# The last stage of a two-layer graph network kernel as explicit periods, with one product fewer per message tile

**Profile.** One profiled execution on the slowest core, in us unless ns is written; L12 is line 12 of the kernel. 1 busy time (PEld: TensorE's weight loads), 2 busy tenths in 40 slices (PEclk: granted clock), 3 DMA queues, 4 the chain that ended last, 5 costly groups with the idle time before them and its releaser, 6 DMA issues. The chain is left out here.

```text
span 2719.3 us, 52666 instructions
## 1 busy us (share of the span) xinstructions
PE 2334.9 (86%) x13118; PEld 1673.9 (62%) x13118; DVE 2087.4 (77%) x6459; ACT 1679.2 (62%) x3410; POOL 1586.7 (58%) x1382
## 2 busy tenths in 40 slices
PE   0899898989898989898982899999599999999994
PEld 0566565656566656565651888888466666666663
DVE  1898898888988888889883888887267767667674
ACT  0787887788878878788770666667233433334332
POOL 3655555555555656565640566666466666666664
PEclk9999999999999999999995999999799999999997
DMA  5555555555555555555561667776455555555562
GB/s 165 164 172 165 158 173 160 165 157 170 162 162 162 169 155 169 156 171 160 164 131 48 186 218 228 230 232 211 140 144 167 167 161 180 163 173 173 165 179 68
DMA packets 278289, 451.71 MB, mean 166 GB/s; under 512 B 92050, under 2 KB 108120, under 8 KB 278018
## 3 DMA queue, kind: packets, MB, share of 16 engines
q1 hardware_dynamic: 200162, 311.98, 38.4%
q0 software_dynamic: 49280, 73.66, 11.2%
q10 hardware_dynamic: 28800, 65.55, 6.7%
HBM read 293.82 MB, written 171.76 MB: 171 GB/s over the span
## 5 line engine op out<-in xcount | busy, mean ns | idle before, releaser
L573 POOL TENSOR_TENSOR r<-q,half 128x4 f32<-128x4 f32 x100 | 102.3, 1023 | 367.9 <-DVE q L947 367.9
L547 POOL DMA_INDIRECT xg<-in_x,sidx x208 | 236.9, 1139 | 100.7 <-issue 61.5
L1166 POOL DMA_INDIRECT x<-x1d,tidx x200 | 224.9, 1125 | 90.8 <-issue 70.0
L1496 POOL DMA_INDIRECT out_rows<-od,tidx x200 | 236.3, 1181 | 66.1 <-issue 66.1
L547 POOL DMA_INDIRECT xg<-in_x,didx x208 | 222.5, 1070 | 56.8 <-issue 56.8
L1480 POOL DMA_INDIRECT xg<-x,sidx x208 | 206.4, 992 | 71.3 <-issue 62.2
L599 PE MATMUL banks<-r,w_sb 80*96 80x512 f32 (+1 forms) x500 | 240.4, 594 | 0.3 <-DVE p_s L813 0.3
L1590 ACT ACTIVATE agg<-banks 128x192 f32<-128x192 f32 x200 | 65.2, 326 | 253.4 <-PE banks L1562 253.4
L743 ACT ACTIVATE x1n<-xn,shift,r 128x160 f32<-128x160 f32 x400 | 175.4, 509 | 61.5 <-ACT outn L775 32.7
L1514 PE MATMUL banks<-hid,w_sb 128*128 128x512 f32 (+1 forms) x400 | 194.5, 599 | 1.2 <-DVE n_s L1626 0.8
L612 PE MATMUL banks<-id_sb,z 128*96 128x128 f32 (+1 forms) x600 | 92.8, 316 | 107.9 <-DVE h_sb L894 55.0
(11 more groups left out here) (235 smaller groups left out, 7462.0 us busy)
## 6 DMA issues: line engine op xcount, KB each, us to landing
ybc<-edge_rows SPq DMA_DIRECT2D x250, 192.0 KB, 5.1
ybc<-edge_rows SPq DMA_DIRECT2D x150, 256.0 KB, 4.1
xn<-in_x SPq DMA_DIRECT2D x100, 320.0 KB, 3.9
x<-x1n ACTq DMA_DIRECT2D x100, 320.0 KB, 3.6
out_rows<-outn ACTq DMA_DIRECT2D x100, 320.0 KB, 2.2
dline<-dst_line SPq DMA_DIRECT2D x100, 256.0 KB
self_rows<-selfo SPq DMA_DIRECT2D x50, 384.0 KB, 2.3
selfo<-self_rows SPq DMA_DIRECT2D x50, 384.0 KB, 3.5
```

Of the source, the lines that this page charges most:

```text
L547: pool.indirect_dma_start(out=xg[u][:, side * TG + t, :], out_offset=None, in_=x, in_offset=bass.IndirectOffsetOnAxis(ap=idx[:, t:t + 1], ...
L1166: pool.indirect_dma_start(out=x1, in_=x1d[u][:, t, :], in_offset=None, out_offset=bass.IndirectOffsetOnAxis(ap=tidx[u][:, t:t + 1], axis=0 ...
L1496: pool.indirect_dma_start(out=out, in_=od[u][:, t, :], in_offset=None, out_offset=bass.IndirectOffsetOnAxis(ap=tidx[u][:, t:t + 1], axis=0 ...
```

**Timings so far.**

| | before |
|---|---|
| time, median of 3 runs | 2730.42 us (2721.75 to 2731.03) |
| the profiled execution: its time, its span | 2721.1 us, 2719.3 us |
| busy share of the span: PE, PEld, DVE, ACT, POOL | 86%, 62%, 77%, 62%, 58% |
| mean share of the DMA engines, last stage from 2300 to 2500 us | 0.57 |
| granted TensorE clock over the span | 0.965 of full speed |
| edge groups of the last stage, first to last start of its first layer on the embedding | 50, from 1946.9 to 2669.3 us |

**Task.**

```python
def _L1_gnn_ref(node_features, edge_sh, edge_embed, W1_s, W1_v, fc_w1, fc_b1, fc_w2, fc_b2, W2_s, W2_v, Wsc_s, Wsc_v, edge_index):
    s = node_features[:, :MUL0]                                   # MUL0 = 64
    v = node_features[:, MUL0:].reshape(n, MUL1, 3)               # MUL1 = 32
    xs = s @ W1_s / np.sqrt(MUL0)
    xv = jnp.einsum('nmc,mk->nkc', v, W1_v) / np.sqrt(MUL1)
    src, dst = (edge_index[0], edge_index[1])
    sh0 = edge_sh[:, 0]
    sh1 = edge_sh[:, 1:4]
    w = jax.nn.silu(edge_embed @ fc_w1 + fc_b1) @ fc_w2 + fc_b2
    ...
    xs_e = xs[src]
    xv_e = xv[src]
    m0_a = w_ss * xs_e * sh0[:, None]
    m1_a = (w_sv * xs_e)[:, :, None] * sh1[:, None, :]
    m1_b = w_vs[:, :, None] * xv_e * sh0[:, None, None]
    m0_b = w_vv * jnp.einsum('emc,ec->em', xv_e, sh1) / np.sqrt(3.0)
    msg = jnp.concatenate([m0_a, m0_b, m1_a.reshape(-1, MUL0 * 3), m1_b.reshape(-1, MUL1 * 3)], axis=1)
    agg = jax.ops.segment_sum(msg, dst, num_segments=n) / np.sqrt(AVG_DEG)
    agg_s = agg[:, :96]
    agg_v = agg[:, 96:].reshape(n, 96, 3)
    out_s = agg_s @ W2_s / np.sqrt(96.0)
    out_v = jnp.einsum('nmc,mk->nkc', agg_v, W2_v) / np.sqrt(96.0)
    out_s = out_s + s @ Wsc_s / np.sqrt(MUL0)
    out_v = out_v + jnp.einsum('nmc,mk->nkc', v, Wsc_v) / np.sqrt(MUL1)
    scalars = jax.nn.silu(out_s[:, :MUL0])
    gates = jax.nn.silu(out_s[:, MUL0:MUL0 + MUL1])
    ...
    return node_features + feats
...
x = _layernorm(x + _L1_gnn_ref(x, edge_attr_4, edge_attr_8, ..., edge_index), axis=-1)
```

**Patch.** The last stage moves from `staggered` to `halves`. Each engine has a list of parts for one period; each part works for the group that is so many periods behind (0 to 6), so seven groups are in flight. The front of the edge work has one set of four PSUM banks for all groups, the messages have two banks, the running sums two. The transfers for the broadcast edge attributes are three per group and no longer four. One fused operand `m_s` takes the place of `m_s01` and `m_s23`: its odd columns carry the scalar part times y0, its even ones the scalar part times one. Its product writes 96 scalar columns and 32 columns that are not yet multiplied by the direction; ScalarE evicts the 96 scalar columns, and VectorE forms the outer product of the 32 with the three direction components (loaded once for all edges, `y_all`), and adds the vector columns to it.

```diff
-    ("l1_xs", 128, 128), ("l1_xv", 96, 96), ("fc1", 128, 128), ("fc2_s01", 128, 128), ("fc2_s23", 128, 128),
+    ("l1_xs", 128, 128), ("l1_xv", 96, 96), ("fc1", 128, 128), ("fc2_s", 128, 128),
     ("fc2_vs", 128, 96), ("fc2_vv", 128, 96),
-    ("l1_s01", 128, 128), ("l1_s23", 128, 64), ("l1_vs", 96, 96), ("l1_vv", 96, 96),
+    ("l1_s", 128, 128), ("l1_vs", 96, 96), ("l1_vv", 96, 96),
...
+            INDEX, GATHER, EDGE, NODE, SUM, SCALE, SCATTER = range(7)
...
+front = [psum[b] for b in range(4)]
+msg_tiles = psum_all[:, 4 * 512:6 * 512].rearrange("p (t f) -> p t f", t=TG)
+VEC0 = 96 + CV
...
-            for n, (row, rows, rep) in enumerate(((Y0, 2, 64), (YX + 1, 2, 64), (Y0, 1, 96), (YX, 3, 32))):
...
+        for n, (row, rows, rep) in enumerate(((ONE, 2, 64), (Y0, 1, 96), (YX, 3, 32))):
...
+        at(GATHER, gather)
+        at(SUM, root)
+        at(SCATTER, scatter)
...
-            job(i, u, 1, ["hid_sb"], W("fc2_s01"), hid[u][:], "w_s01")
-            job(i, u, 2, [], W("fc2_s23"), hid[u][:], "w_s23")
-        if k == 4:
-            job(i, u, 3, ["q_s23"], W("fc2_vs"), hid[u][:], "w_vs")
-            job(i, u, 0, ["q_vv"], W("fc2_vv"), hid[u][:], "w_vv")
-        if k == 5:
-
-            for name in ("m_s01", "m_s23", "m_vs", "m_vv"):
-                pe.wait_ge(s4[name], new(i, u))
-            for t in range(TG):
-                o = B(u, 1 + t // 2)[:, (t % 2) * MSG:(t % 2 + 1) * MSG]
-                ee = slice(t * P, (t + 1) * P)
-                pe.matmul(o[:, 0:128], m_s01[u][:, ee], W("l1_s01"), start=True, stop=False, skip_group_check=True)
-                pe.matmul(o[:, 128:192], m_s23[u][:, ee], W("l1_s23"), start=False, stop=False, skip_group_check=True)
-                pe.matmul(o[:, 96:192], m_vs[u][:, ee], W("l1_vs"), start=False, stop=False, skip_group_check=True)
-                last = pe.matmul(o[:, 0:96], m_vv[u][:, ee], W("l1_vv"), start=False, stop=True, skip_group_check=True)
-                if t == 1:
-                    last.then_inc(s4["msg_ps0"], 1)
-            last.then_inc(s4["msg_ps1"], 1)
...
-        if 7 <= k < 7 + TG:
-            t = k - 7
-            o = B(u, 1 + t % 2)[:, 0:MSG]
-            n = 8 * i + 4 * u + t
-            prev = agg[u][:, t - 1, :] if t else agg[1 - u][:, TG - 1, :]
-            if t == 0:
-                pe.wait_ge(s4["msg_sb0"], new(i, u))
-                pe.wait_ge(s4["msg_sb1"], new(i, u))
...
+    def transpose(i, u):
+        pe.wait_ge(xg4[u], 64 * i + 64)
+        wait_before(pe, s4["q_vv"], i, u)
+        wait_before(pe, s4["m_s"], i, u)
...
+    def layer_1(i, u):
+        pe.wait_ge(s4["Ts_sb"], new(i, u))
+        wait_before(pe, s4["m_vv"], i, u)
+        job(3, W("l1_xs"), Ts[u][:], "xs_ps")
+        pe.wait_ge(s4["Tv_sb"], new(i, u))
+        job(0, W("l1_xv"), Tv[u][:], "xv_ps")
+
+    def weights_s(i, u):
+        pe.wait_ge(s4["hid_sb"], new(i, u))
+        job(1, W("fc2_s"), hid[u][:], "w_s")
+
+    def weights_vs(i, u):
+        job(2, W("fc2_vs"), hid[u][:], "w_vs")
+
+    def weights_vv(i, u):
+        pe.wait_ge(s4["q_s"], new(i, u))
+        job(3, W("fc2_vv"), hid[u][:], "w_vv")
+
+    def message(i, u):
+        for name in ("m_s", "m_vs", "m_vv"):
             pe.wait_ge(s4[name], new(i, u))
+        wait_before(pe, s4["msgv_sb"], i, u)
+        for t in range(TG):
+            o = msg_tiles[:, t, :]
+            ee = slice(t * P, (t + 1) * P)
+            pe.matmul(o[:, 0:VEC0], m_s[u][:, ee], W("l1_s"), start=(t % 2 == 0), stop=False, skip_group_check=True)
+            pe.matmul(o[:, VEC0:VEC0 + 96], m_vs[u][:, ee], W("l1_vs"), start=False, stop=False, skip_group_check=True)
+            last = pe.matmul(o[:, 0:96], m_vv[u][:, ee], W("l1_vv"), start=False, stop=(t % 2 == 1), skip_group_check=True)
+        last.then_inc(s4["msg_ps"], 1)
+
+    def tile(i, u, t):
+        n = 8 * i + 4 * u + t
+        o = psum[6 + t % 2][:, 0:MSG]
+        prev = agg[u][:, t - 1, :] if t else agg[1 - u][:, TG - 1, :]
+        if t == 0:
+            pe.wait_ge(s4["msgv_sb"], new(i, u))
+            pe.wait_ge(s4["sel_sb"], new(i, u))
+        if not isinstance(n, int) or n >= 2:
+            pe.wait_ge(s4["agg_sb"], n)
+        pe.matmul(o, sel[u][:, 0, t, :], msg[u][:, t, :], start=True, stop=False)
+        pe.wait_ge(s4["agg_sb"], n + 1)
+        pe.matmul(o, sel[u][:, 1, t, :], prev, start=False, stop=True).then_inc(s4["agg_ps"], 1)
+
+    def period(i, u):
+        at = in_turn(i, u)
+        at(EDGE, transpose)
+        at(EDGE, hidden)
+        at(NODE, message)
+        at(EDGE, layer_1)
+        at(EDGE, weights_s)
+        at(NODE, tile, 0)
+        at(EDGE, weights_vs)
+        at(NODE, tile, 1)
+        at(EDGE, weights_vv)
+        at(NODE, tile, 2)
+        at(NODE, tile, 3)
-    staggered(pe, ITERS, 11, 16, step)
+    halves(pe, ITERS, SCATTER, period)
...
+    def message(i, u):
+        act.wait_ge(s4["msg_ps"], new(i, u))
+        wait_old_sums(act, s4["agg_ps"], i, u)
+        nc.scalar.activation(msg[u][:, :, 0:96], msg_tiles[:, :, 0:96], ACT.Copy).then_inc(s4["msgs_sb"], 1)
...
+    def period(i, u):
+        at = in_turn(i, u)
+        at(EDGE, turned_s)
+        at(SUM, gate)
+        at(EDGE, turned_v)
+        at(EDGE, hidden)
+        at(NODE, message)
+        at(SCALE, scale, 0)
+        at(NODE, tile, 0)
+        at(SCALE, scale, 1)
+        at(NODE, tile, 1)
+        at(NODE, tile, 2)
+        at(NODE, tile, 3)
...
-            v.tensor_tensor(m_s01[u][:], ybc[u][:, 0, :], B(u, 3)[:, :], ALU.mult).then_inc(s4["q_s01"], 1)
-            v.tensor_tensor(m_s23[u][:], ybc[u][:, 1, :], B(u, 3)[:, :], ALU.mult).then_inc(s4["q_s23"], 1)
-            dve.wait_ge(s4["xv_ps"], new(i, u))
-            v.tensor_tensor(m_vs[u][:], ybc[u][0:96, 2, :], B(u, 0)[0:96, :], ALU.mult).then_inc(s4["q_vs"], 1)
-            v.tensor_tensor(m_vv[u][:], ybc[u][0:96, 3, :], B(u, 0)[0:96, :], ALU.mult).then_inc(s4["q_vv"], 1)
...
+    def outer(i, u):
+        dve.wait_ge(s4["msgs_sb"], new(i, u))
+        v.tensor_tensor(uy[u][:], msg_tiles[:, :, 96:VEC0].unsqueeze(2).broadcast_to([P, TG, 3, CV]),
+                        y_all[:, bass.ds((2 * i + u) * (3 * TG), 3 * TG)].rearrange("p (t c) -> p t c", c=3)
+                        .unsqueeze(3).broadcast_to([P, TG, 3, CV]), ALU.mult).then_inc(s4["uy_sb"], 1)
+        dve.wait_ge(s4["uy_sb"], new(i, u))
+        v.tensor_tensor(msg[u][:, :, 96:MSG], msg_tiles[:, :, VEC0:VEC0 + 96], uy[u][:].rearrange("p t c k -> p t (c k)"),
+                        ALU.add).then_inc(s4["msgv_sb"], 1)
+
+    def spread(i, u):
+        dve.wait_ge(y4[u], 48 * i + 48)
+        dve.wait_ge(s4["xs_ps"], new(i, u))
+        wait_old(dve, s4["msg_ps"], i, u)
+        v.tensor_tensor(m_s[u][:], ybc[u][:, 0, :], front[3][:, :], ALU.mult).then_inc(s4["q_s"], 1)
+        dve.wait_ge(s4["xv_ps"], new(i, u))
+        v.tensor_tensor(m_vs[u][:], ybc[u][0:96, 1, :], front[0][0:96, :], ALU.mult).then_inc(s4["q_vs"], 1)
+        v.tensor_tensor(m_vv[u][:], ybc[u][0:96, 2, :], front[0][0:96, :], ALU.mult).then_inc(s4["q_vv"], 1)
+
+    def weigh(i, u):
+        for bank, rows, wname, bias, m, q_ok, done in ((1, 128, "w_s", "b_s", m_s, "q_s", "m_s"),
+                                                       (2, 96, "w_vs", "b_vs", m_vs, "q_vs", "m_vs"),
+                                                       (3, 96, "w_vv", "b_vv", m_vv, "q_vv", "m_vv")):
+            dve.wait_ge(s4[wname], new(i, u))
+            dve.wait_ge(s4[q_ok], new(i, u))
+            v.scalar_tensor_tensor(m[u][:], front[bank][0:rows, :], V(bias, rows), m[u][:], ALU.add, ALU.mult
+                                   ).then_inc(s4[done], 1)
+
+    def period(i, u):
+        at = in_turn(i, u)
+        at(SUM, add_self)
+        at(SCALE, shifted)
+        at(EDGE, select)
+        at(SUM, residual)
+        at(NODE, outer)
+        at(EDGE, spread)
+        at(EDGE, weigh)
+        at(SCALE, indices)
+        at(NODE, target)
...
+    blk("l1_s")[1::2, 0:96] = g1("W2_s")[:64]
+    blk("l1_s")[0::2, 96:128] = g1("W2_v")[0:64]
```

More of the change, by code:

```diff
@@ L1437, in load_idx, with load_edges @@
                     def load_idx(i, u):
+                        if not (isinstance(i, int) and i == 0):
+                            sp.wait_ge(xg4[u], 64 * i)
+                        sp.sem_inc(go, 1)
                         sp.dma_start(sidx[u][:], src_idx[bass.ds(2 * i + u, 1)].rearrange(group)).then_inc(ix4[u], 16)
-                    def step(i, u, k):
+                    def load_edges(i, u):
                         g1 = bass.ds(2 * i + u, 1)
                         cols = bass.ds(i * CHUNK + u * GROUP, GROUP)
[L1443 to L1446, removed]
-                            for n, (row, rows, rep) in enumerate(((Y0, 2, 64), (YX + 1, 2, 64), (Y0, 1, 96), (YX, 3, 32))):
[L1448 to L1463, removed]
@@ new lines, in load_edges @@
+                        wait_old(sp, s4["sel_sb"], i, u)
+                        sp.sem_inc(go, 1)
```

(115 more changed lines are left out.)

197 lines of the change are left out of this document (51 added, 146 removed).

**Estimate beforehand.** It took TensorE to pace the last stage before, and TensorE, GpSimd and VectorE's chain to meet at 12.65 us per group after. 50 x 2.1 = 105 us saved, less 6 us for filling and draining, gave 2632 us, range 2598 to 2672.

**Outcome.** The edit saved 4.5% of the run time.

| | before | after |
|---|---|---|
| time, median | 2730.18 us (2721.75 to 2731.03, 4 runs) | 2604.39 us (2603.90 to 2607.23, 4 runs) |
| the profiled execution's span | 2719.3 us | 2605.4 us |
| start to start of two groups, last stage | 14.74 us | 12.06 us |
| PE, DVE, ACT, POOL busy, of 200 us from 2300 us | 185.9, 143.4, 79.0, 131.7 us | 196.5, 171.5, 94.8, 161.2 us |

The ratio is 0.9551, with a 95% interval from 0.9535 to 0.9566: 4.5% less time, 126 us.

The account below looks back on a forecast made before the run.

Parts of the forecast that it names:

- TensorE's own need after the change: Last stage: TensorE's 13.7 us per group less 1.7 us of removed engine time, so 12.0 us per group.
- TensorE sets this pace: Last stage before: TensorE, busy 185.9 of 200 us or 13.7 us per group, sets the 14.74 us between groups.
- removed work: One of four hidden-layer products and one of four per message tile: 115 us busy, three quarters engine time, 1.7 us per group.
- GpSimd is the next bound: Last stage after: GpSimd's own work with gaps between transfers takes about 12.1 us per group.
- TensorE's wait for the last weighted operand: Last stage: this wait, 48.3 us or 1.0 per group, goes because another group's turning and embedding product stand between.
- The new wait ahead of the first sum tile: Last stage after: TensorE waits there for ScalarE's eviction and two VectorE operations, given 0.6 us.
- Filling and draining: Last stage: seven groups in flight instead of three cost perhaps 6 us.
- VectorE stayed as forecast: Last stage: VectorE loses a multiply and a weighting, gains an outer product and an addition, staying near 10.6 us per group.
- a chain through three engines: Last stage, slower side: strict order's waits add 2.5 us more, group 15.2 us, kernel about 2755 us; slower given 0.03.

**Why the prediction came near, and where its reasons failed.**

The forecast was 2632 us with a range of 2598 to 2672; the kernel took 2604 us. The sum took TensorE's own need after the change, 12.0 us per group, added what it still waits, and let it meet GpSimd and VectorE at 12.65 us. What set the pace, before (14.74 us) and after (12.06 us), was not TensorE's need, so that the number came so near is in part luck.

**"TensorE sets this pace" (before).** This step failed. It rested on TensorE being busy 93% of the time. The kernel before was paced by a round, a closed chain of waits through three engines, of 14.75 us: VectorE's stretch of 9.84 us, the message product of 3.79 us on TensorE, then on ScalarE the message eviction and behind it the gates, for which VectorE stood waiting 4 us in each group. Two runs of the old order show it. With one of the four products with the hidden layer and one of the four per message tile taken out, 1.76 us of TensorE's work per group by the starts of its instructions, the group fell by 0.84 us only (14.74 to 13.90 us; 2681 us in all). With no work taken out, but the gates computed ahead of the next group's message evictions, it fell by as much (13.90 us; 2684 us). The main cause of the measured 126 us is thus two things together: the new order has the gates ahead of the message eviction, which opens the round (VectorE's wait for them went from 196.3 to 1.0 us in all), and TensorE's smaller work can then count for more (1.39 us per group and no longer 0.84). Groups in us apart:

| | TensorE's work of before | two products fewer |
|---|---|---|
| old order | 14.74 | 13.90 |
| new order | 13.45 | 12.06 |

The entry of 13.45 is the changed kernel with the two products put back as duplicates (2674 us). The order is worth 1.29 or 1.84 us and the removed work 0.84 or 1.39 us, by what is changed first: neither alone gives half of the 2.68 us. The new order comes here with the rest of the change (other banks, the outer product on VectorE, one broadcast transfer fewer). Of its 1.29 us, moving the gates alone gave 0.84 us in the old order; the other 0.45 us no run took apart, nor was the old order run with the gates moved and the products taken out at once.

**The sizes.** I took 1.7 us per group of removed work; the starts give 0.86 us for the hidden product and 0.9 us for the fourth message product, so that was right. TensorE's need I put at 12.0 us, from overlapping busy times. By the starts of its instructions its own work after is 11.3 us per group, and the rest of the 12.06 us are gaps. I mis-sized this term by 0.7 us, and with it the group, which I set 0.65 us above it: 12.65 us forecast, 12.06 us measured. That is 29 us over the stage, and the forecast missed by 28 us. Sized rightly, the same sum would have given 11.95 us, near the measured pace as well, but by luck: TensorE's own need does not set it, as the next step shows. The Trainium skill, page "Perfetto Trace Analysis", section "Identifying the Most-Contended Engine", says that matmul busy time is no good measure of how near TensorE is to its limit. This case agrees: the busy share was 93% before, where its own work by starts was 13.1 of 14.74 us (89%), and 98% after, where it was 11.3 of 12.06 us (94%). The same section of the Trainium skill would have one optimise first the engine with the highest occupancy, with TensorE judged by the busy share of its weight loads and by the share of its peak arithmetic that it delivers. In the stretch from 2300 to 2500 us before, VectorE was busy 72%, the weight loads 63% and ScalarE 40%; yet moving one ScalarE instruction gained as much as taking out both products.

**"GpSimd is the next bound", near 12.1 us.** Its own need is indeed near that: from 2160 to 2500 us after the change it waited for no other engine at 12.15 us per group, and the chain of waits that ended last runs along it for 14% of the span. But it is not the pace. With one of its four gathers per group replaced by a plain transfer from another queue it waited 1.0 us more per group, and the groups stayed 12.04 us apart (12.06 with all four on GpSimd). The pace after is a second round: VectorE 6.57 us from the node's own part to the end of the message's vector columns, TensorE 4.94 us over the four sum tiles and two weight products, ScalarE 0.33 us, hand-overs 0.30 us, 12.14 us. An added operation of 34 us in all on VectorE cost 27 us when it lay in VectorE's stretch of this round, and 1 us when it lay in VectorE's wait for the last eviction.

**Waits and drain.** TensorE's wait for the last weighted operand, 48.3 us in all before, is gone after, as forecast. The new wait ahead of the first sum tile, forecast at 0.6 us per group, is 0.28 us in the timeline (2309.85 to 2310.13 us; the hidden product before it runs 0.86 us from 2308.99). Filling and draining cost 7.5 us where I had given 6. VectorE stayed as forecast at the same work: 10.6 us per group before ((143.4 / 200) x 14.74) and 10.4 us after ((171.5 / 200) x 12.1).

I had named a chain through three engines, made by the strict order, as the way to a slower kernel. The new order did make it, and it is the pace; but at 12.14 us it is shorter than the round of 14.75 us that the old order had.

**What to carry to other kernels.**

Where several engines are busy for much of the time (here 40 to 93% before) and none is full, follow one repeated wait around until it comes back to its own instruction, and add up the round: if the sum is the period, that round is the likely pace, and only work on it counts, until another round or an engine's own work is the longest. Look in such a round for an instruction that was ready and stood in its queue behind one that was not; to move it can gain as much as to remove work. To test a supposed round, put the same small piece of work once inside and once into a wait of the same engine.

**What the runs showed of the hardware.**

The first stage, which none of the edits touches, took about 10 us longer in five of the eight profiled executions. Busy time by stretch, granted clock third from the end, first of the profiled run before:

```profile
90.00:100.00 10.00, 6.22 (x26) 3.35 (x26) 8.31 (x24) 6.11 (x12) 4.86 (x5) 0.98 0.49 150
100.00:110.00 10.00, 10.00 (x56) 7.33 (x55) 9.14 (x23) 8.96 (x17) 6.31 (x6) 0.85 0.37 110
110.00:120.00 10.00, 8.01 (x47) 5.50 (x47) 9.42 (x33) 7.18 (x14) 4.35 (x4) 1.00 0.31 112
```

and of the profiled run after:

```profile
90.00:100.00 10.00, 6.74 (x28) 3.53 (x26) 7.16 (x20) 5.01 (x11) 4.17 (x5) 0.97 0.43 115
100.00:110.00 10.00, 9.11 (x25) 5.69 (x26) 8.87 (x25) 8.95 (x17) 7.60 (x6) 0.50 0.36 123
110.00:120.00 10.00, 10.00 (x44) 8.91 (x42) 7.05 (x26) 2.58 (x7) 2.19 (x3) 0.50 0.26 94
```

In both TensorE had been busy 6.2 to 6.7 of the 10 us before. The clock then fell for a moment in the one, and stayed at 0.50, the lower of its two levels (1.2 GHz), for these 20 us in the other, although TensorE was busy for 19.1 of them. The last start of one of the stage's products (L599 with `zs`) was at 1402.9 us in the one and at 1413.2 us in the other. Of the eight profiled executions three have the early end (the kernel before, the one with TensorE's work put back, the one with less on GpSimd), with a clock of 0.84 or 0.85 from 100 to 110 us and of 1.00 in the next 10 us; five have the late one, all at 0.50 for these 20 us. The thirtieth record of another line (L599 with `r`) starts at 133.1 to 133.3 us in the three and at 140.3 to 141.9 us in the five, so most of the 10 us is lost there. TensorE's busy time from 90 to 100 us does not tell them apart: 5.9 to 6.2 us in the three, 5.8 to 6.7 us in the five. What decides was not tried. Executions of one kernel spread by up to 14 us here, and the distance between groups in the last stage told the theories apart better than the total time.

GpSimd's indirect transfers (128 rows of 640 bytes) occupy it for 0.96 to 1.02 us at the median, with 0.30 us between two; single ones take 1.7 to 1.9 us. The long ones are among the longest pieces of the chain of waits after, on an engine that is not the pace.
